# A macaron block (mixture of experts, linear attention, mixture of experts): the output projection of a pair of heads one step later

**Profiler page.** The page is one execution under the profiler, slowest core; times in us unless marked ns, Lnnn a source line. Parts: engine busy times, 40 slices in busy tenths (PEclk is TensorE's granted clock), DMA queues, the critical chain, the costliest instruction groups (busy, mean ns, idle before and its releaser), DMA issues.

```text
span 1294.6 us, 32789 instructions
## 1 busy us (share of the span) xinstructions
PE 912.6 (70%) x12808; PEld 746.4 (58%) x12808; DVE 1067.5 (82%) x2172; ACT 677.6 (52%) x950; POOL 766.8 (59%) x635
## 2 busy tenths in 40 slices
PE   3204979878867877777876887876987868939800
PEld 3204968756756655656655665655665657838800
DVE  6887778978899999999999898999899958628933
ACT  2113757646654554554655665654764737627600
POOL 2278638527865656656665555546887930768364
PEclk9556999989998988998998998988998969969965
DMA  9322424300000000000000000000000012324331
GB/s 331 139 94 88 135 73 117 92 26 8 8 8 8 6 5 8 8 6 7 6 8 1 2 2 2 2 1 14 14 12 12 18 41 67 104 84 126 84 91 51
DMA packets 69508, 61.77 MB, mean 48 GB/s; under 512 B 8304, under 2 KB 60016, under 8 KB 69104
## 3 DMA queue, kind: packets, MB, share of 16 engines
q1 hardware_dynamic: 60448, 42.64, 10.9%
q0 software_dynamic: 8192, 16.79, 4.3%
q10 hardware_dynamic: 720, 0.23, 0.1%
HBM read 30.80 MB, written 28.84 MB: 46 GB/s over the span
## 4 chain that ended last, share of the span: by engine, by line
DVE 39%; PE 24%; POOL 15%; issue 13%; ACT 7%; DMA 1%; DVEq 0%; POOLq 0%; ACTq 0%; SPq 0%
POOL xs L634 8%; DVE arena_a L1211 5%; DVE arena_c L1216 4%; DVE arena_b L1259 4%; PE bank L965 4%; PE bank L967 3%; PE bank L966 3%; DVE arena_c L826 3%; ACT arena_b L1133 3%; DVE xn_new L424 2%; POOL arena_b L663 2%; DVE arena_c L1275 2%; DVE arena_c L1220 2%; ACT arena_b L1139 2%; DVE arena_c L1225 2%
## 5 line engine op out<-in xcount | busy, mean ns | idle before, releaser
L634 POOL DMA_INDIRECT xs<-xhl,slot_idx x128 | 154.1, 1204 | 95.7 <-issue 54.6
L801 ACT ACTIVATE arena_c<-bank,s_pre 128x1024 f32<-128x1024 f32 x92 | 102.4, 1113 | 162.2 <-PE bank L742 156.6
L1363 POOL TENSOR_TENSOR arena_a<-arena_a 128x1024 f16<-128x1024 f32 x64 | 138.9, 2170 | 59.5 <-ACT arena_a L1139 58.8
L1345 POOL TENSOR_TENSOR arena_a<-arena_b,trig_rows 128x512 f32<-128x512 f32 x128 | 160.1, 1271 | 8.4 <-issue 8.4
L1139 ACT ACTIVATE arena_c<-arena_a 128x1024 f16<-128x1024 f32 x64 | 67.7, 1057 | 172.8 <-DVE arena_a L1211 172.8
L755 PE MATMUL bank<-wdn_hi,arena_c 128*128 x736 | 130.3, 221 | 32.4 <-DVE arena_c L826 32.4
L663 POOL DMA_INDIRECT arena_b<-ys,slot_idx x96 | 108.9, 1135 | 66.3 <-DMA ys<-arena_b 38.7
L826 DVE SCALAR_TENSOR_TENSOR arena_c<-arena_c,s_h 128x1024 f16<-128x1024 f32 x92 | 125.1, 1360 | 22.3 <-ACT arena_c L806 22.2
L1139 ACT ACTIVATE arena_b<-arena_b 128x512 f16<-128x512 f32 x128 | 79.9, 625 | 101.6 <-DVE arena_b L1242 101.5
L756 PE MATMUL bank<-wdn_hi,arena_c 128*128 x736 | 130.3, 221 | 0.0
L757 PE MATMUL bank<-wdn_lo,arena_c 128*128 x736 | 130.2, 221 | 0.0
(11 more groups left out here) (224 smaller groups left out, 3719.3 us busy)
## 6 DMA issues: line engine op xcount, KB each, us to landing
arena_b<-xs SPq DMA_DIRECT2D x92, 128.0 KB
ys<-arena_b SPq DMA_DIRECT2D x92, 128.0 KB
xs<-arena_c SPq DMA_DIRECT2D x2, 3072.0 KB, 18.6
arena_a<-in_w_up SPq DMA_DIRECT2D x1, 2048.0 KB, 12.6
arena_b<-in_w_down SPq DMA_DIRECT2D x1, 2048.0 KB, 14.0
xs<-xhl,slot_idx POOLq DMA_INDIRECT x128, 2.4
out_x<-x_tok SPq DMA_DIRECT2D x8, 256.0 KB, 2.5
arena_b<-ys,slot_idx POOLq DMA_INDIRECT x96
```

Source lines behind the costliest of these rows:

```text
L634: nc.gpsimd.indirect_dma_start(d["xs"][half], bass.IndirectOffsetOnAxis(slot_idx[:, half, choice, t:t + 1], axis=0), xhl[:, half, t, :], N ...
L1345: i = nc.gpsimd.tensor_tensor(q_trig[h], q_relu[h], trig_rows[:, bass.ds(u * BLK, BLK)], ALU.mult)
L1363: nc.gpsimd.tensor_tensor(q_lo, arena_a[:, 0:2 * BLK], q_hi, ALU.subtract).then_inc(a["q_lo_done"], 1)
```

**Timings so far.**

| what | value |
|---|---|
| time, median of 3 runs | 1299.18 us (1298.2 to 1302.33) |
| the profiled execution | 1296.48 us, its span 1294.6 us |
| TensorE, matmul | 912.6 us busy, 70% |
| VectorE | 1067.5 us, 82% |
| ScalarE | 677.6 us, 52% |
| GpSimd | 766.8 us, 59% |
| chain that ended last | VectorE 39%, TensorE 24%, GpSimd 15%, issue 13%, ScalarE 7% |

**Task.**

```python
x = x + 0.5 * ffn(layernorm(x))      # 8 experts, top 2, gelu, then a layernorm inside
x = x + attn(layernorm(x))
x = x + 0.5 * ffn(layernorm(x))      # x: 4 x 1024 tokens x 128 features, float32

def attn(x):                         # 16 heads of 64, no softmax; tokens in order
    Q, K, V = x @ Wq + bq, x @ Wk + bk, x @ Wv + bv
    Qc, Qs = relu(Q) * cos(t), relu(Q) * sin(t)
    Kc, Ks = relu(K) * cos(t), relu(K) * sin(t)
    # over t, by head: S_cos += Kc V^T, S_sin += Ks V^T, z_cos += Kc, z_sin += Ks
    num = Qc @ S_cos + Qs @ S_sin
    den = maximum(Qc . z_cos + Qs . z_sin, 1e-6)
    return concat_heads(num / den) @ Wo + bo
```

**Modification.** The output projection of step `s - 2` stands in step `s` behind the state products, where that of step `s - 1` stood at the end of step `s`. The addition of the attention to `x`, the bias behind it and the layer norm pieces stand one step later too. TensorE gets waits for the low part of the transposed output where others use the same bank.

```diff
             def transpose_out(s):
                 pe.wait_ge(a["o32_done"], s + 2)
+                at_least(pe, a["ot_lo_done"], s)
...
                 i.then_inc(a["st_done"], 1)
+
+                if s > 1:
+                    if hp == 2:
+                        pe.wait_ge(a["att_sum"], n + 1)
+                    project_out((hp - 2) % NHP, s - 2)
 
                 if hp < NHP - 1:
                     project_q(pe, n, hp + 1, s + 1, (0, 1))
...
-                if hp:
-                    if hp == 1:
-                        pe.wait_ge(a["att_sum"], n + 1)
-                    project_out(hp - 1, s - 1)
-                else:
-                    if n > 0:
-                        project_out(NHP - 1, last_step(n - 1))
+                if n and hp in (3, 4, 5, 7):
+                    at_least(pe, a["ot_lo_done"], s)
...
+            project_out(NHP - 2, last_step(NBLK - 1) - 1)
             transpose_out(last_step(NBLK - 1))
             project_out(NHP - 1, last_step(NBLK - 1))
...
             def beside(n, hp):
-                if hp == 1:
+                if hp == 2:
                     if n > 0:
                         v.wait_ge(a["att_x"], n)
                         ln_stats(v, 1, n - 1)
-                if hp == 2:
+                if hp == 3:
                     if n > 0:
                         ln_apply(v, 1, n - 1)
...
-                    if hp == 3:
+                    if hp == 4:
                         finish_apply(v, late)
-                    if hp == 4:
+                    if hp == 5:
                         v.wait_ge(f["fin_x"], late + 1)
                         ln_stats(v, 0, late)
...
-                        if hp == 0:
+                        if hp == 1:
                             if n > 0:
                                 add_attention(v, n - 1)
...
-                        if hp == 0:
+                        if hp == 1:
                             if n > 0:
                                 add_bias(n - 1)
-                        if hp == 1:
+                        if hp == 2:
                             if n > 0:
                                 ln_power(g, 1, n - 1)
...
-                        if 0 < n <= EARLY and hp == 4:
+                        if 0 < n <= EARLY and hp == 5:
                             ln_power(g, 0, EARLY + n - 1)
```

**Estimate beforehand.** No single engine was taken as full; a loop through VectorE, TensorE and ScalarE bounds a step of about 10 us. 26 us more for the new place, 6 us off for the old: +20 us, 1319 us, range 1302 to 1331.

**Outcome.** The kernel now needs 3.6% more time.

| | before | after |
|---|---|---|
| time, median of 10 runs each | 1298.62 us (1293.68 to 1302.33) | 1344.53 us (1340.39 to 1348.98) |
| ratio, 95% interval | | 1.0357 (1.0335 to 1.0379) |
| profiled execution's span | 1294.6 us | 1343.6 us |
| division of the first step to that of the last | 746.1 us | 788.4 us |
| VectorE busy | 1067.5 us | 1050.6 us |

The change costs 45.9 us (3.6%). Of the 49.0 us between the two profiled spans 42.3 lie between the first division and the last. Another 5.1 lie ahead of the first one (295.2 us before, 300.3 after), where the change does nothing: of the kernels further down, one has 294.7 us there and the other five 298.6 to 300.3. VectorE does the same work in less busy time and yet ends later, so it must wait longer.

A forecast was written before the change was run, and what follows sets the result against it.

The forecast's parts named there:

- no work is added and twelve matmuls step onto the loop: TensorE: twelve output projection matmuls move from ahead of the scores to between state products and query projections, on the loop.
- they cost 0.67 us in a step: Ahead of the query projections: twelve matmuls at a spacing of 0.055 us cost about 0.67 us.
- this is paid in 39 of 64 steps, 26 us: ScalarE's relu: 27 waits in 440 us make about 39 in some 630 us of attention; times 0.67, 26 us more.
- the old place cost something and 6 us come back: Ahead of the scores: VectorE's waits there about 5 us in all, 0.36 us won in the long step; 6 us off.
- the pieces moved a step later cost nothing: Layer norm and addition of attention move a step with their readers and should cost nothing; end drain 0.7 us longer.
- the predicted 20 us: Whole kernel: the sum of the prediction's terms, +20 us, for a time of 1319 us.
- The rival: Scores held by the projection's wait for transposed output's low part; 0.36 us won in 40 steps, about 1286 us; faster: 0.13.

**Why the prediction had the direction and not the size.**

The main cause of the slowdown is the place: the output projection's twelve matmuls were moved from a spot where they cost nothing to one on the loop between VectorE's low part of the values and its low part of the probabilities. With twelve unused matmuls put there in the kernel before and nothing else changed, the kernel took 1320.7 us instead of 1299.1. A second cause is TensorE's clock. In the old place TensorE waited for the transposed output and then ran the projection right ahead of the scores; with the lag of a step this is gone, and TensorE comes to the scores and state products at the lower clock more often. The prediction of 1319 us (1302 to 1331) had the first and missed the second; measured were 1344.5.

- That no work is added and twelve matmuls step onto the loop: right. With the change but the projection moved on behind the query projections the kernel took 1320.6 us, and with the old place and the lag kept 1307.0.
- That they cost 0.67 us in a step: right where nothing else is mixed in. Such steps went from 9.6 to 10.25 us, and ScalarE's idle time before the relu from 0.45 to 1.12.
- That this is paid in 39 of 64 steps, 26 us: wrong. The count took the relu's 27 waits seen in 440 us for the steps that can pay, and stretched them over an attention of 630 us. From the first division to the last it lasts 746 us, and over the whole trace of the kernel before the relu had waited 53 times. A step whose relu had not waited can pay too, as soon as its slack is below 0.67 us. Twelve unused matmuls in the new place of the kernel before raised VectorE's wait for the probabilities' high part by 38.5 us, which is 62 times 0.62.
- That the old place cost something and 6 us come back: this is the step that failed, together with the next. TensorE did start the scores sooner, 10 us after the division in all steps together instead of 24. But VectorE's wait for the scores did not shrink; it was 5.1 us before and 6.7 after. And what had stood ahead of the scores had kept up the clock. Without it the state products took 69.2 us instead of 60.5, over 1.1 us in 21 steps instead of 5, and the query projections 98.6 instead of 93.3; in the step whose clock was read, scores and state products ran at a granted clock of 0.50, 1.2 GHz. With the wait and twelve unused matmuls put back into the old place of the changed kernel the state products took 61.8 us and the whole 1331.0, 13.5 us less. Instead of 6 us off, about 13 had to be put on.
- That the pieces moved a step later cost nothing: wrong by about 8 to 10 us. With the lag alone, in the old place, the kernel took 1307.0, 7.9 us over before. That is a net figure: its state products and query projections took 15.1 us longer than before, so it has a loss by the clock too, and the operations of VectorE that collide with GpSimd took 10.9 less. The changed kernel with the unused matmuls that keep the clock up took 10.3 us more than the kernel before with twelve matmuls on the loop. VectorE's waits for the scores and for the output ahead of the denominators are 11.1 us longer there, one of them 5.1 us, where GpSimd had been held by the addition to `x` that came a step later. No run took the moved pieces or waits away one by one, so what each costs is not shown.
- Not foreseen, and in favour of the change: VectorE's collisions with GpSimd, operations that last longer while GpSimd works. The two most affected, the low part of the probabilities and the variance of a layer norm, took 21.0 us less in the changed kernel. With the twelve matmuls on the loop of the kernel before they took 19.6 less, which is why the place alone costs 21.6 us net and not 38.5. That the predicted 20 us stand so near this net number is luck: too few steps, and no collisions, cancelled.
- The rival, that the old place was a brake and its removal would give 1286 us: it fell. Twice the matmuls in the old place left the time at a ratio of 1.000 (0.997 to 1.003).

Step by step from the kernel before to the changed one: 21.6 us for the place net of collisions, 10.3 for the lag, 13.5 for the clock, 45.4 in all beside the 45.9 measured. Each is the difference of two kernels on one path, so that they add up is no test of them, and each is uncertain by some 5 us. The shares also depend on the order: on the other path the lag alone costs 7.9 us and the place, put in after it, 37.5. The collisions going down is read from the traces; no run took them away by themselves, so what exactly shifts them stays open.

**What to carry to other kernels.**

Before an in-order engine's work is moved out of a wait, ask what the wait hides and what stands behind the new place: here twelve matmuls ahead of an operation that waited for a slower engine were free, and the same twelve at the head of the loop lengthened VectorE's wait in nearly every step. Count the steps that can pay by their slack, not by the waits seen so far. And where TensorE idles behind another engine's long piece, matmuls that run right ahead of the critical ones can be worth their place for the clock alone, as 13.5 us were here, even when they compute nothing that could not be done later.

**What the hardware showed that was not expected.**

- More TensorE work made the kernel faster: twelve unused matmuls in a step took the changed kernel from 1344.5 to 1331.0 us, since the state products ran slow, over 1.1 us, in 7 steps instead of 21. In one step, behind an idle stretch of 2.93 us, the granted clock stayed at 1.00 where the changed kernel had 0.50 in scores, state products and output projection. In the kernel before the clock fell in that step too, but on the output projection and the scores, and it was back at 0.92 in the stretch of the state products.
- A VectorE operation of 1.22 us, the low part of the probabilities, lasted 6.62 while GpSimd ran four instructions in a row, and 7.5 us at most in the changed kernel. The variance of 4 elements a partition, 0.17 us at its shortest, took up to 5.45 us (15.4 us for 16 of them in the kernel before); that longest one began 0.37 us after the first of four such lines of GpSimd and ended 0.03 us after the last. The Trainium skill, "GPSIMD Engine Reference", "Specifications", names the shared SBUF interfaces, for operations with two SBUF inputs or in a mode with two ports; the low part of the probabilities has two such inputs, and the traces agree.
- Such collisions shift with a microsecond of work elsewhere: the same two operations took 99.1 to 123.2 us in all, over the kernel before, the changed one and the six beside them. With twelve matmuls a step put behind the state products of the kernel before, VectorE's waits grew by 38.5 us, these two operations shrank by 19.6, and the time grew by 21.6.
